# Layer units written out instead of looped, the C product in two pieces, and a new order of gelu and result in the attention

## What was changed

Three things. The helper that ran the units as a rolled loop now writes all 16 out on VectorE, ScalarE, GpSimd and TensorE. GpSimd's C product is one instruction for each of the step's two channel tiles, and TensorE's state sum of a tile waits only for that tile's product. In the attention the mean of squares and `rstd` of the next batch come ahead of the variance of the MLP's norm, gelu's two pieces stand at different places in ScalarE's list, and of the four result halves (output tile, half of the hidden channels) the order is changed, with the last one of a batch put into the batch after.

```diff
--- before.py
+++ after.py
@@ -239,12 +239,9 @@
             less = ET if m[0] == "cv" and not early(i, 0) else 0
             return KINDS[m[0]][1], KINDS[m[0]][2] * of_unit(i, m) + m[1] + 1 - less
 
-        def over_units(eng, unit):
-            unit(0, 0, True)
-            with eng.Fori(0, (UNITS - 2) // 2) as j:
-                unit(2 * j + 1, 1, True)
-                unit(2 * j + 2, 0, True)
-            unit(UNITS - 1, (UNITS - 1) % 2, False)
+        def over_units(unit):
+            for i in range(UNITS):
+                unit(i, i % 2, i < UNITS - 1)
 
         block = ctx.enter_context(nc.Block())
 
@@ -282,7 +279,7 @@
                     sp.wait_ge(dbu_ok, STEPS * i + 2 * (m - PAIRS_AHEAD) + 2)
                 sp.dma_start(Bs[:, at, :], rows[p, n:n + 2, :].unsqueeze(0).broadcast_to([P, 2, T])).then_inc(b_in[j], 16)
                 if used:
-                    sp.wait_ge(c_mul, STEPS * i + 2 * (m - PAIRS_AHEAD) + 2)
+                    sp.wait_ge(c_mul, GT * (STEPS * i + 2 * (m - PAIRS_AHEAD) + 2))
                 sp.dma_start(Cs[:, at, :],
                              rows[p, NS + n:NS + n + 2, :].unsqueeze(0).broadcast_to([P, 2, T])).then_inc(c_in[j], 16)
 
@@ -337,7 +334,7 @@
                 g, n = s // NS, s % NS
                 if n == 0:
                     pool.wait_ge(tail_ok, i + 1)
-                pool.wait_ge(c_mul, STEPS * i + s + 1)
+                pool.wait_ge(c_mul, GT * (STEPS * i + s + 1))
                 if not (early(i, 1) and s == 0):
                     pool.wait_ge(tail_sum, STEPS * i + s)
                 y = y_tail[p][:, grp(g), :]
@@ -374,8 +371,9 @@
                     pool.wait_ge(c_in[m % PAIRS_AHEAD], 16 * (STEPS // 2 // PAIRS_AHEAD * i + m // PAIRS_AHEAD + 1))
                     pool.wait_ge(scanned, STEPS * i + s + 1)
                     t = st[s % SLOTS]
-                    row = Cs[:, s % ROWS, :].unsqueeze(1).broadcast_to([P, GT, T])
-                    nc.gpsimd.tensor_tensor(t[:], t[:], row, ALU.mult).then_inc(c_mul, 1)
+                    for e in range(GT):
+                        nc.gpsimd.tensor_tensor(t[:, e, :], t[:, e, :], Cs[:, s % ROWS, :],
+                                                ALU.mult).then_inc(c_mul, 1)
                     if s:
                         add_tail(i, p, s - 1)
                     elif not early(i, 1):
@@ -402,7 +400,7 @@
                             scaled_input(i + 1, q, 0)
 
             norm(0)
-            over_units(pool, unit)
+            over_units(unit)
             add_tail(UNITS - 1, (UNITS - 1) % 2, STEPS - 1)
             gate_tail(UNITS - 1, (UNITS - 1) % 2, 1)
             residual(UNITS - 1)
@@ -461,8 +459,8 @@
 
             def state_sum(i, p, s, e):
                 g, n = s // NS, s % NS
+                pe.wait_ge(c_mul, GT * (STEPS * i + s) + e + 1)
                 if e == 0:
-                    pe.wait_ge(c_mul, STEPS * i + s + 1)
                     if n == 0 and not (early(i, 1) and g == 0):
                         pe.wait_ge(gated, 2 * i + g)
                 lo = e * MAIN
@@ -511,7 +509,7 @@
             pe.wait_ge(consts, 2)
             for n, m in enumerate(FIRST):
                 chunk(-1, 1, m, (-1, FIRST[n - 4]) if n >= 4 else None)
-            over_units(pe, unit)
+            over_units(unit)
             end = (UNITS - 1) % 2
             for e in range(GT):
                 state_sum(UNITS - 1, end, STEPS - 1, e)
@@ -759,7 +757,7 @@
                 softplus(0, 1, part)
             skip_tails(0, 0)
             skip_diagonals(0)
-            over_units(act, unit)
+            over_units(unit)
             for c in range(2 * KD):
                 take_chunk(UNITS, UNITS % 2, ("op", c))
 
@@ -848,7 +846,7 @@
             dt_first()
             dve.wait_ge(dtx_ok, 2 * ET)
             copy_u_tail(0, 0)
-            over_units(dve, unit)
+            over_units(unit)
             gate(UNITS - 1, (UNITS - 1) % 2, 1)
 
 
@@ -1170,10 +1168,12 @@
             for b in range(B):
                 behind, ahead = b > 0, b + 1 < B
                 scores(b, 0)
-                if behind:
-                    var3(b - 1)
                 if ahead:
                     ms(b + 1)
+                if behind:
+                    var3(b - 1)
+                if b > 1:
+                    result(b - 2, 1, 1)
                 scores(b, 1)
                 if behind:
                     hidden(b - 1, 0, 1)
@@ -1186,9 +1186,9 @@
                 if behind:
                     hidden(b - 1, 3)
                 scores(b, 3)
+                if behind:
+                    hidden(b - 1, 4)
                 turn(b, 1)
-                if behind:
-                    hidden(b - 1, 4)
                 if ahead:
                     var1(b + 1)
                 if behind:
@@ -1205,19 +1205,18 @@
                 if ahead:
                     query(b + 1, 1)
                 if behind:
+                    result(b - 1, 1, 0)
+                heads(b, 1)
+                if behind:
                     result(b - 1, 0, 1)
-                heads(b, 1)
-                if behind:
-                    result(b - 1, 1, 0)
                 project(b, 0)
-                if behind:
-                    result(b - 1, 1, 1)
                 project(b, 1)
                 mean3(b)
             var3(B - 1)
+            result(B - 2, 1, 1)
             hidden(B - 1, *range(KH))
-            for j in range(KD):
-                for half in range(2):
+            for half in range(2):
+                for j in range(KD):
                     result(B - 1, j, half)
 
         @block.scalar
@@ -1293,14 +1292,11 @@
                                              bias=ln3_s[:, KD + k:KD + k + 1])
                 a.then_inc(xn3_ok, 1)
 
-            def gelu(b):
+            def gelu(b, n):
                 half = KH // 2
-                for n in range(2):
-                    act.wait_ge(hid_out, KH * b + half * (n + 1))
-                    e = hT[:, half * n:half * n + half, :]
-                    nc.scalar.activation(e, e, ACT.Gelu).then_inc(gelu_ok, 1)
-                if b < B - 1:
-                    nc.scalar.preload_act_table_set(LN_EXP)
+                act.wait_ge(hid_out, KH * b + half * (n + 1))
+                e = hT[:, half * n:half * n + half, :]
+                nc.scalar.activation(e, e, ACT.Gelu).then_inc(gelu_ok, 1)
 
             nc.scalar.preload_act_table_set(LN_EXP)
             square1(0)
@@ -1331,13 +1327,13 @@
             square1(1)
             for b in range(B):
                 behind, ahead = b > 0, b + 1 < B
+                if ahead:
+                    rstd1(b + 1)
                 if behind:
                     rstd3(b - 1)
                 exps(b, 0)
                 if behind:
                     shift3(b - 1)
-                if ahead:
-                    rstd1(b + 1)
                 exps(b, 1)
                 unload(b, 0)
                 if ahead:
@@ -1349,21 +1345,26 @@
                     shift1(b + 1)
                 exps(b, 3)
                 unload(b, 2)
+                if behind:
+                    gelu(b - 1, 0)
                 unload(b, 3)
                 if ahead:
                     query_out(b + 1, 0)
-                if behind:
-                    gelu(b - 1)
                 heads_out(b, 0)
+                if behind:
+                    gelu(b - 1, 1)
                 if ahead:
                     query_out(b + 1, 1)
                 heads_out(b, 1)
                 if b + 2 < B:
                     square1(b + 2)
+                if behind:
+                    nc.scalar.preload_act_table_set(LN_EXP)
                 square3(b)
             rstd3(B - 1)
             shift3(B - 1)
-            gelu(B - 1)
+            for n in range(2):
+                gelu(B - 1, n)
 
         @block.vector
         def _(dve):
@@ -1469,11 +1470,13 @@
             for b in range(B):
                 behind, ahead = b > 0, b + 1 < B
                 softmax_shift(b, 0)
-                if behind:
-                    scale3(b - 1)
-                softmax_shift(b, 1)
                 if ahead:
                     scale1(b + 1)
+                if behind:
+                    scale3(b - 1)
+                if b > 1:
+                    result_out(b - 2, 1)
+                softmax_shift(b, 1)
                 if behind:
                     hidden_out(b - 1, 0)
                 normalise(b, 0)
@@ -1500,11 +1503,10 @@
                     hidden_out(b - 1, 6, 7)
                     result_out(b - 1, 0)
                 residual(b, 0)
-                if behind:
-                    result_out(b - 1, 1)
                 residual(b, 1)
                 centre3(b)
             scale3(B - 1)
+            result_out(B - 2, 1)
             hidden_out(B - 1, *range(KH))
             for j in range(KD):
                 result_out(B - 1, j)
```

More of the change, by code:

```diff
@@ L1172, in _ @@
                 scores(b, 0)
+                if ahead:
+                    ms(b + 1)
```

(22 more changed lines are left out.)

## The program it belongs to

```python
def mamba_block(x, ...):
    xz = jnp.einsum('bsd,ed->bse', x, ip_w)
    xi, z = jnp.split(xz, 2, axis=-1)
    xi = silu(causal_conv4(xi) + cb)
    dt, Bm, Cm = jnp.split(jnp.einsum('bse,fe->bsf', xi, xp_w), [16, 32], axis=-1)
    dt = softplus(dt @ dtp_w.T + dtp_b)
    dA = jnp.exp(dt[..., None] * A)                      # 512 channels x 16 states
    dBu = dt[..., None] * Bm[:, :, None, :] * xi[..., None]
    # over the positions: h = dA * h + dBu;  y = sum over states of h * C
    y = (ys + xi * Dp) * silu(z)
    return jnp.einsum('bsd,ed->bse', y, op_w)
for l in range(4):
    h = h + mamba_block(rmsnorm(h, norm_w[l]), ...)
x = rmsnorm(h, final_norm_w)[:, 64:, :]
# cross-attention: 16 heads of 16, 512 queries, 64 keys
x = x + (softmax(q @ k.T * scale) @ v) @ Wproj + bproj
h = jax.nn.gelu(layernorm(x) @ W1 + b1, approximate=False)   # 256 -> 1024
x = x + (h @ W2 + b2)                                        # 1024 -> 256
```

## Where the time went without the edit

| | |
|---|---|
| time, median of 3 runs | 2616.49 us (2612.86 to 2617.33) |
| the profiled execution's own time | 2616.83 us |
| its span in the trace | 2614.8 us |
| TensorE matmul busy | 2208.4 us (84%) |
| VectorE busy | 2208.0 us (84%) |
| ScalarE busy | 1620.8 us (62%) |
| GpSimd busy | 1889.3 us (72%) |
| granted TensorE clock, mean | 0.933 |

### Its profile

The page is one execution under the profiler, slowest core; times in us unless marked ns, Lnnn a source line. Parts: engine busy times, 40 slices in busy tenths (PEclk is TensorE's granted clock), DMA queues, the critical chain, the costliest instruction groups (busy, mean ns, idle before and its releaser), DMA issues. The chain is left out here.

```text
span 2614.8 us, 23628 instructions
## 1 busy us (share of the span) xinstructions
PE 2208.4 (84%) x6128; PEld 1112.1 (43%) x6128; DVE 2208.0 (84%) x1285; ACT 1620.8 (62%) x2644; POOL 1889.3 (72%) x1193
## 2 busy tenths in 40 slices
PE   6698889898989797989798998989898976567878
PEld 4344444444445353535353544444444432233333
DVE  1899999899999998999999998999999999545542
ACT  5767666758585858576757676767667663233321
POOL 0679797989898888888888988898979898500000
PEclk9789999999989999999998999999999988879899
DMA  3434343533433434442533434434343343100000
GB/s 94 151 137 145 138 144 108 182 141 134 153 138 134 146 136 156 144 145 101 184 138 132 145 139 153 145 141 145 141 141 138 139 144 144 53 7 1 8 8 16
DMA packets 89034, 319.56 MB, mean 122 GB/s; under 512 B 14720, under 2 KB 19264, under 8 KB 88896
## 3 DMA queue, kind: packets, MB, share of 16 engines
q1 hardware_dynamic: 86256, 318.23, 34.6%
q10 hardware_dynamic: 2640, 0.06, 0.1%
HBM read 314.97 MB, written 3.28 MB: 122 GB/s over the span
## 5 line engine op out<-in xcount | busy, mean ns | idle before, releaser
L378 POOL TENSOR_TENSOR st<-st,Cs 128x1152 f32<-128x1152 f32 x512 | 1346.5, 2630 | 331.7 <-DVE st L825 330.9
L825 DVE TENSOR_TENSOR_SCAN st<-dA,ps 128x1152 f32<-128x1152 f32 x512 | 1307.4, 2554 | 57.0 <-DVE ps L815 10.8
L469 PE MATMUL ps<-st,ident 128*128 128x512 f32 x2048 | 1094.4, 648 | 199.1 <-POOL st L378 116.8
L657 ACT ACTIVATE dA<-dt,nega 128x575 f32<-128x575 f32 x1024 | 761.8, 766 | 75.6 <-DVE st L825 73.8
L815 DVE TENSOR_TENSOR ps<-ps,Bs 128x1152 f32<-128x1152 f32 x512 | 699.5, 1366 | 71.4 <-issue 18.9
L469 PEld LDWEIGHTS ps<-st,ident 128*128 128x128 f32 x2048 | 379.7, 200 | 613.4 <-issue 300.5
L459 PE MATMUL ps<-xn,w_in 128*128 128x288 f32 x1024 | 309.7, 430 | 21.4 <-ACT sz L560 12.4
L459 PEld LDWEIGHTS ps<-xn,w_in 128*128 128x128 f32 x1024 | 200.2, 199 | 189.3 <-issue 52.6
L427 PE MATMUL ps<-wexp,conv_diag 128*128 128x288 f32 x992 | 259.8, 405 | 0.0
L344 POOL TENSOR_TENSOR y_tail<-y_tail,st 128x128 f32<-128x128 f32 x512 | 233.5, 456 | 0.1
L427 PEld LDWEIGHTS ps<-wexp,conv_diag 128*128 128x128 f32 x992 | 188.1, 190 | 97.0 <-issue 43.0
(11 more groups left out here) (132 smaller groups left out, 1836.1 us busy)
## 6 DMA issues: line engine op xcount, KB each, us to landing
Bs<-bc_rows SPq DMA_DIRECT2D x256, 576.0 KB, 4.1
Cs<-bc_rows SPq DMA_DIRECT2D x256, 576.0 KB, 3.7
w_in<-in_w_dram SPq DMA_DIRECT2D x4, 1024.0 KB, 5.0
w_out<-out_w_dram SPq DMA_DIRECT2D x4, 512.0 KB, 3.6
w_s<-w_dram SPq DMA_DIRECT2D x2, 1024.0 KB, 8.6
outT_dram<-res SPq DMA_DIRECT2D x8, 256.0 KB, 2.0
h<-xT_dram SPq DMA_DIRECT2D x2, 768.0 KB, 8.9
bc_rows<-rstd SPq DMA_DIRECT2D x16, 72.0 KB, 1.6
```

The lines of the kernel that those rows point to most:

```text
L378: nc.gpsimd.tensor_tensor(t[:], t[:], row, ALU.mult).then_inc(c_mul, 1)
L469: mm = nc.tensor.matmul(y_ps[:, lo:lo + MAIN], ident[:], st[s % SLOTS][:, e, 0:MAIN], start=n == 0, stop=n == NS - 1)
L657: a = nc.scalar.activation(dA[s % SLOTS][:, e, 1:T], dt[p][:, et, 1:T], ACT.Exp, scale=nega[:, et * NS + n:et * NS + n + 1])
L825: nc.vector.tensor_tensor_scan(st[s % SLOTS][:].rearrange("p e t -> p (e t)"), dA[s % SLOTS][:].rearrange("p e t -> p (e t)"), dbu, 0.0, A ...
```

## Measured

Faster: a run takes 1.5% less time than it did.

| | before | after |
|---|---|---|
| time, median | 2615.81 us (4 runs) | 2576.39 us (4 runs, 2574.24 to 2578.72) |
| the profiled execution's own time | 2616.83 us | 2578.72 us |
| span in the trace | 2614.8 us | 2577.0 us |
| TensorE matmul busy | 2208.4 us (84%) | 2195.4 us (85%) |
| VectorE busy | 2208.0 us (84%) | 2207.2 us (86%) |

The ratio after to before is 0.9851, 95% interval 0.9834 to 0.9868: 39.4 us faster. The forecast was 49.5 us (2616.5 - 2567).

The account below looks back on a forecast made before the run. VectorE was taken to set the pace of the layer units, TensorE's order that of the attention. Terms: 2616.5 - 28 (jumps) - 24 (attention) + 2.5 (GpSimd, first unit) = 2567 us, range 2550 to 2590 us.

Parts of the forecast that it names:

- the jumps of the rolled loop: Layer units: writing the loop out removes VectorE's 18.9 us on "issue" and some 9 us of short waits, 28 us.
- 24 us off in the attention: Three attention batches: gelu in two pieces and a moved result half save 8 us a batch, 24 us in all.
- 2.5 us on for GpSimd in the first unit: First layer unit: GpSimd runs late there, so its longer step is not hidden and about 2.5 us are lost.
- The rival of slow straight code: Layers: fetch stalls of 0.15 us in each of 512 steps add 77 us, 2642 us; slower by over 0.2% given 0.04.
- The C product in two pieces: GpSimd in the layers: 1410 ns a piece, step from 3.09 to 3.27 us, hidden under VectorE's 4.1 us except first unit.
- TensorE's earlier sums bound nothing: Layers: TensorE can start its state sum earlier, but it bounds nothing there; no gain counted.
- Gelu's two pieces: Three attention batches: removes TensorE's 4.00 us wait for gelu and 3.0 us of a slower result half, 7 us each.
- The moved result half: Attention: 3.6 us of work moves into the next batch's start, where idle is 1.47 us; 1 us net a batch.

## Afterwards

### Why the prediction was right in its range and wrong in its parts

The forecast was 2567 us by three terms: 28 us off for the jumps of the rolled loop, 24 us off in the attention, 2.5 us on for GpSimd in the first unit. 2576.4 us were measured. The main cause of the gain is the attention's new order: with it alone in the kernel before, the time fell by 31.2 us, from 2615.05 to 2583.84 us. The layers' part added 7.4 us to that (6.6 us in the trace), a quarter of what was forecast.

**The jumps: the waits went, the time did not.** VectorE's 18.9 us on "issue" and the 10.1 us of small waits did go (0.8 and 0.5 us stayed). The failed step was to take these waits for the time they would give back. The step left out is what VectorE meets next: its gate product needs TensorE's last state sums of the old unit, and those stood in TensorE's list behind a mean of squares that waits for ScalarE's square of the next unit's input. At the unit start looked at, the last sum ended 13.4 us after VectorE's copy of u that opens the unit, before and after the change. VectorE, no longer held, came to the gate up to 2.4 us too early, and its wait there rose from 6.4 to 26.0 us between 300 and 2200 us. With those sums put ahead of the mean, the changed kernel took 2547.3 us, 29.1 us less; the same edit in the rolled kernel gave 7.4 us. With this wait gone, the layers' change is worth 29.2 us by the times and 22.8 us by the traces, and the 28 us lie between the two.

The prediction also misread two of its rows. All 6.4 us of the gate's waits, which the prediction counted to the jumps, stand at unit starts without a jump (2.02 us at 358.13 us, for one). And of the 34 small waits only 16, 4.2 of the 10.1 us, stand within 12 us of a jump; the others are at the other unit starts and in the middle of every second unit. They went with the loop all the same. Which part of the loop's turn they and the "issue" waits belong to, no run parts.

By the Trainium skill, Runtime: NRT & Kernel Launch, section "Instruction fetch mechanics", a taken branch whose target isn't held must fetch it before it goes on, while straight code is streamed ahead. This case's traces agree with it: 4.07 us of "issue" at the jump ahead of 488.08 us, and only 0.8 us in all from 300 to 2200 us once the code was straight. The same skill, Advanced Engine Details and Errata, section "Control Flow Timing", gives about 51 ns for an unconditional branch and 108 ns for one with a comparison; the waits of 1.02 to 4.07 us here are far more.

**The rival of slow straight code did not come.** It said that straight code must be fetched all along and could hold the engines 0.15 us in each step. VectorE stood 0.8 us on "issue" from 300 to 2200 us, and its steps stay 4.1 us apart.

**The C product in two pieces: sized right, its price too high, its use open.** One piece takes 1409 ns against 1410 ns read off. But the 2.5 us for the first unit weren't paid: from this copy to that of the next unit it took 137.98 us before (71.35 to 209.33 us) and 137.82 us after (69.82 to 207.64 us). The prediction also said that TensorE's earlier sums bound nothing. But the gate at a unit's start waits for just such a sum. Written out with the product whole, the kernel took 2582.0 us, and in its trace the layers ended at 2276.3 us, not earlier than the rolled loop's, where the changed kernel's ended at 2269.05 us. So in the profiled executions the layers' small gain came with the pieces. By the times this is not settled (2568.6 to 2585.2 us against 2574.2 to 2578.7 us). The difference goes with TensorE's clock at the unit starts: the gate waited 2.07 to 2.43 us in all 13 units between 300 and 2200 us with the product whole, and 0.74 to 0.95 us in three of them in pieces. Why the clock was higher in those three is open. With the gate's wait gone, the layers end at 2241.55 us whole and at 2241.51 us in pieces.

**The attention: right mechanism, terms mis-sized.** Gelu's two pieces were to give 7 us in each of three batches: 4.00 us of TensorE idle and 3.0 us by which the next product ran slow. Both are gone, and the first result half takes 3.60 us. In the third of these batches, though, the kernel before had

```profile
2548.11 5.18 PE L1152 MATMUL mj<-hT,w_s 128*128 128x512 f32 x8 [4.43 <-ACT hT L1301]
```

so the 21 us should have been 20. The moved result half was put at 1 us a batch, 3 us in all; with it back in its own batch the kernel took 2589.5 us, 13.1 us more (in the trace, all that comes behind the first mean over `xr`, the attention's output ahead of the MLP's norm, is 11.5 us longer). The step that failed took the idle ahead of the hidden product, 1.47 us, for all that the half could fill. In the new order that idle would be 3.19 us, and the hidden product behind it ran 5.40 us instead of 3.70 us. And in its own batch the half took 3.6 us ahead of the second projection, where without it TensorE only waits 0.84 us. The rest of the new order gave 31.2 - 13.1, about 18 us by the times, and by the traces, where the whole new order takes 32.5 us less behind that mean (254.8 to 222.2 us), 32.5 - 11.5 = 21 us, so gelu's 21 us were about right in sum. Batch by batch they were not: 4.1, 9.5 and 6.1 us, and 1.3 us in the last MLP. In the first of them the new order opened an idle of 3.19 us ahead of the hidden product, which then ran 6.44 us.

The granted clock is part of this. In the stretch of 2470 to 2488 us of the kernel before, around the 4.00 us idle for gelu, it was 0.72 of 2.4 GHz on average, between its two levels 1.2 and 2.4 GHz; over the changed kernel's third batch it was 1.00, with TensorE busy 55.1 of its 61.65 us. By the Trainium skill, TensorE: Matmul & The Clock Gate, section "Loop structure matters more than you think", matmuls kept close together stay at the high clock and a long wait drops it; these rows agree. At the unit starts of the layers the idle just before does not tell the clock: four products with the ones took 2.07 us after 2.26 us of idle (486.90 us) and 1.21 us after 3.07 us of idle (215.41 us).

The total came near by luck: 21 us too much for the layers, 7 us too little for the attention, 2.5 us of cost that wasn't there, and small rests.

### What to carry to other kernels

A wait that a change removes gives time back only until the next wait on the same engine (here 29 us of waits went and 7 us came back as time). Look, at a place that lacks the cost already, for what then ends last: the unit starts without a jump showed it. An order that puts the next stage's first work ahead of the old stage's last makes the one wait for the other's inputs, and a delay elsewhere can hide this. A piece of independent work put into an idle of TensorE can gain more than the idle: three halves of 3.6 us gave 13.1 us here, as the product behind the idle ran faster too.

### What the runs showed of the hardware that was not expected

- A jump back of the rolled loop held VectorE between 1.02 us (ahead of 758.63 us) and 4.07 us (ahead of 488.08 us), and the scans behind it start 0.26 us after their product for two or three steps more, as they do at the unit starts without a jump. Written out, these waits are gone.
- GpSimd's extra 512 instructions, 71 us of busy time, left VectorE's durations as they were: the scan 2554 ns before and 2553 ns after, the B product 1366 ns in both.
- The same twelve products on TensorE (eight of the mean of squares, four of the state sums) took 5.6 us at a granted clock of 0.70 and 3.9 us at 1.00 in one execution of one kernel, and the wait of VectorE behind them was 2.43 and 0.74 us.
- The first stretch of the attention took 84.40 us in the kernel before and 80.13 us in the rolled kernel with only the last state sums moved, though the attention's program is the same in both. At its start, over 21 us, the granted clock was 0.70 in the one and 0.84 in the other.
